# Attention in batches of two steps with sums closed every eight, and the shared expert in three fp32r products with long weight runs

**Trace summary.** The page is one execution under the profiler, slowest core; times in us unless marked ns, Lnnn a source line. Parts: engine busy times, 40 slices in busy tenths (PEclk is TensorE's granted clock), DMA queues, the critical chain, the costliest instruction groups (busy, mean ns, idle before and its releaser), DMA issues. The chain is left out here.

```text
span 2515.9 us, 33772 instructions
## 1 busy us (share of the span) xinstructions
PE 2260.2 (90%) x12573; PEld 1146.9 (46%) x12573; DVE 1612.5 (64%) x1817; ACT 1342.6 (53%) x1720; POOL 388.9 (15%) x306
## 2 busy tenths in 40 slices
PE   5999969999999999999999999959869999999990
PEld 3788843333333333333333333324447555555550
DVE  3443318999989999898998989937876122221222
ACT  2333328888888888888888888803321222222220
POOL 0000001200112001110012110133300122222220
PEclk7999979999999999999999999979979999999995
DMA  5444367400563005630056300077730999999977
GB/s 197 169 168 184 147 182 145 85 6 16 108 127 81 10 11 112 127 81 10 5 113 132 81 10 6 1 222 232 227 132 23 342 331 338 332 341 339 331 252 276
DMA packets 226688, 379.34 MB, mean 151 GB/s; under 512 B 25008, under 2 KB 107984, under 8 KB 226576
## 3 DMA queue, kind: packets, MB, share of 16 engines
q1 hardware_dynamic: 205264, 316.91, 42.2%
q0 software_dynamic: 17088, 52.54, 7.3%
q10 hardware_dynamic: 4224, 8.39, 0.9%
HBM read 292.01 MB, written 85.74 MB: 150 GB/s over the span
## 5 line engine op out<-in xcount | busy, mean ns | idle before, releaser
L651 ACT ACTIVATE at_w<-s_ps 128x1024 f32<-128x1024 f32 (+3 forms) x1152 | 1043.0, 954 | 235.1 <-PE s_ps L727 227.8
L685 DVE TENSOR_TENSOR at_acc<-at_acc,at_w 128x2048 f32<-128x2048 f32 (+1 forms) x480 | 1022.0, 2129 | 62.6 <-POOL at_w L708 16.1
L727 PE MATMUL s_ps<-at_q_stack,at_k_stack 128*128 128x512 f32 (+3 forms) x2304 | 663.7, 408 | 22.1 <-DMA at_vals<-v_scratch 22.1
L742 PE MATMUL num_ps<-at_w,at_vals 128*32 128x512 f32 (+3 forms) x4608 | 576.3, 572 | 59.8 <-POOL at_w L708 39.7
L727 PEld LDWEIGHTS s_ps<-at_q_stack,at_k_stack 128*128 128x128 f32 x2304 | 378.4, 189 | 533.0 <-ACT at_w L651 415.0
L708 POOL TENSOR_SCALAR_AFFINE_SELECT at_w<-at_w 128x512 f32<-128x512 f32 x128 | 183.9, 1449 | 1230.9 <-ACT at_w L651 1230.4
L742 PEld LDWEIGHTS num_ps<-at_w,at_vals 128*32 128x32 f32 x4608 | 95.2, 108 | 260.7 <-issue 175.3
L1386 POOL DMA_INDIRECT acc_scratch<-e_y,e_to_rows x64 | 92.1, 1438 | 372.9 <-DMA acc_scratch<-e_y,e_to_rows 139.8
L685 DVE TENSOR_TENSOR at_acc<-at_w 128x2048 f32<-128x2048 f32 (+1 forms) x48 | 105.6, 2199 | 48.3 <-ACT at_w L651 48.3
L291 DVE SCALAR_TENSOR_TENSOR f_parts<-proj_ps,f_parts 128x512 fp32r<-128x512 f32 x64 | 44.2, 691 | 132.0 <-ACT f_parts L235 131.8
L1059 PE MATMUL d_y_ps<-d_woT,d_oT 128*128 128x512 f32 x256 | 115.2, 605 | 10.5 <-POOL d_oT L885 10.5
(11 more groups left out here) (193 smaller groups left out, 2196.6 us busy)
## 6 DMA issues: line engine op xcount, KB each, us to landing
at_k_stack<-k_scratch SPq DMA_DIRECT2D x128, 256.0 KB, 5.1
at_q_stack<-q_scratch SPq DMA_DIRECT2D x128, 256.0 KB, 8.1
first_wg<-in_L_ffn_w_gate_dram SPq DMA_DIRECT2D x16, 1536.0 KB, 7.6
first_wu<-in_L_ffn_w_up_dram SPq DMA_DIRECT2D x16, 1536.0 KB, 11.4
first_wd<-in_L_ffn_w_down_dram SPq DMA_DIRECT2D x16, 1536.0 KB, 11.1
e_wg<-in_L_ffn_w_gate_dram SPq DMA_DIRECT2D x16, 1536.0 KB, 7.6
e_wu<-in_L_ffn_w_up_dram SPq DMA_DIRECT2D x16, 1536.0 KB, 11.4
e_wd<-in_L_ffn_w_down_dram SPq DMA_DIRECT2D x16, 1536.0 KB, 12.3
```

The lines of the kernel that those rows point to most:

```text
L651: nc.scalar.activation(w[:, step % 4, 2 * half:2 * half + 2, q0:], s_ps[:, pair_banks(step, half), q0:], ACT.Relu, bias=SHIFT).then_inc(re ...
L685: nc.vector.tensor_tensor(total, prev, w[:, step % 4, :, q0:], ALU.add).then_inc(added, 1)
L727: last = nc.tensor.matmul(s_ps[:, banks.start + n, q0:], kst[:, h, j * P:(j + 1) * P], qst[:, i % 4, h, q0:], start=True, stop=True)
L742: last = nc.tensor.matmul(num[h * HD:(h + 1) * HD, q0:], vals[:, j, h * HD:(h + 1) * HD], w[:, step % 4, h, q0:], start=(j == 0), stop=last_j)
```

**Old kernel.**

| what | value |
|---|---|
| time, median of 3 | 2517.22 us |
| the profiled execution's own time, and its span | 2517.55 us, 2515.9 us |
| busy over the span: PE, DVE, ACT, POOL | 2260.2, 1612.5, 1342.6, 388.9 us |
| 900 to 1400 us (attention): PE, DVE, ACT busy | 475.93, 452.89, 414.68 us of 500 |
| 2200 to 2300 us (experts): PE busy, DMA share, rate | 98.25 us, 1.00, 342 GB/s |
| matmul group of the shared down product (L1144), 24 tiles | 69.7 us |

**Task.**

```python
h = layernorm(x) * (1 + ca) + sa                 # x: (1, 4096, 512)
q, k, v = proj(Wq), proj(Wk), proj(Wv)           # 16 heads of 32
w = where(causal, relu(q @ k.T * scale + 0.1), 0)
w = w / (sum(w, -1) + 1e-6)
x = x + ga * ((w @ v) @ Wo.T)
h = layernorm(x) * (1 + cb) + sb
top_vals, top_idx = top_k(h @ w_router.T, 4)     # 64 experts, 64 slots each
y = silu(x_ec @ w_gate) * (x_ec @ w_up) @ w_down # per expert, 512 -> 384 -> 512, added by weight
shared = silu(h @ w_sh_gate) * (h @ w_sh_up) @ w_sh_down
out = x + gb * (experts + shared)
```

**Modification.** The attention plan emits both score halves of two steps, then the value products of the two steps before; sums are closed every 8 steps. The shared expert splits activations and weights into a high and a low fp32r part and sums three products; its gate and up products run over 512 columns (the first two groups of four tiles) or 256 columns (twelve groups of two tiles, spread over 30 expert pairs as "u" and "t" items). A partition's rows of the expert weights are now neighbours in memory. The expert loop is unrolled in the program; index copies ahead of the indirect transfers go.

```diff
-CHUNK = 16
+CHUNK = 8
 def attention_plan(NT):
+    for batch in range(len(steps) // 2 + 8):
+        now, before = steps[2 * batch:2 * batch + 2], steps[2 * batch - 2:2 * batch] if batch else []
+        for g, i, j in now:
+            plan += [("s", g, i, j), ("t", g, i, j)]
...
+        for g, i, j in before:
+            plan.append(("p", g, i, j))
...
+        for g, i, j in now:
+            plan.append(("a", g, i, j))
+            if ends_chunk(i, j):
+                later(batch + 2, "d", g, i, j // CHUNK)
...
+THREE = ((0, 0), (1, 0), (0, 1))
+def gate_up_products(nc, gu, sh, h, f):
+    for j in range(2):
+        for n, (a, m, k) in enumerate((a, m, k) for a, m in THREE for k in range(KT)):
+            yield nc.tensor.matmul(gu[:, j, :], sh[a][:, j, k, f * P:(f + 1) * P], h[m][:, k, :],
+                                   start=(n == 0), stop=(n == len(THREE) * KT - 1))
+def down_products(nc, ps, hid, dn, t):
+    for n, (a, m, f) in enumerate((a, m, f) for a, m in THREE for f in range(FT)):
+        yield nc.tensor.matmul(ps, hid[m][:, f, t * P:(t + 1) * P], dn[a][:, f, :], start=(n == 0),
+                               stop=(n == len(THREE) * FT - 1))
...
 def load_pair(...):
-        sp.dma_start(w[:, :, :, :], src[bass.ds(n * 2, 2), :, :].rearrange("e (k p) i -> p e k i", p=P)
+        sp.dma_start(w[:, :, :, :], src[2 * n:2 * n + 2, :, :].rearrange("e (p k) i -> p e k i", p=P)
-    sp.dma_start(wd[:, :, :, :], w_down[bass.ds(n * 2, 2), :, :].rearrange("e (f p) c -> p e f c", p=P)
+    sp.dma_start(wd[:, :, :, :], w_down[2 * n:2 * n + 2, :, :].rearrange("e (p f) c -> p e f c", p=P)
...
 experts_part, TensorE:
+            for n in range(NS):
+                early, beside = items_of(n)
+                if early[0]:
+                    products, count, _, ready = begin(*early)
+                    some(products, count).then_inc(ready, 1)
...
+                if beside[0]:
+                    products, count, late, ready = begin(*beside)
+                    some(products, count - late)
...
 dense_part, once, before its loop:
+            nc.scalar.copy(sh[0][:, :, :, :], gate_up).then_inc(sh_hi, 1)
+            nc.scalar.copy(dn[0][:, :, :], down).then_inc(sh_hi, 1)
+            pool.tensor_tensor(sh[1][:, :, :, :], gate_up, sh[0][:, :, :, :].bitcast(F32), ALU.subtract
+            pool.tensor_tensor(dn[1][:, :, :], down, dn[0][:, :, :].bitcast(F32), ALU.subtract).then_inc(sh_lo, 1)
```

More of the change, by code:

```diff
@@ L41, in wait_apart, with every @@
     eng.sem_inc(passed, 1)
+def every(row, step, first):
+    return row.rearrange("p (n s) -> p n s", s=step)[:, :, first]
 def chained(eng, sem, base=0):
@@ L375, in turn_columns @@
                 for k in range(KT):
-                    last = nc.tensor.transpose(turned[:, n % 2, k * P:(k + 1) * P],
-                                               rows[:, m, k * P:(k + 1) * P], ident[:, :])
+                    part = rows[:, m, k * P:(k + 1) * P] if m in (SA, CA) else every(rows[:, m, :], KT, k)
+                    last = nc.tensor.transpose(turned[:, n % 2, k * P:(k + 1) * P], part, ident[:, :])
                 last.then_inc(turned_ready, 1)
@@ new lines, in attention_plan, with later @@
+    steps = [(g, i, j) for g in range(NG) for i in range(NT) for j in range(TB * (i + 1))]
+    plan, due = [], {}
+    def later(batch, *entry):
+        due.setdefault(batch, []).append(entry)
+    for batch in range(len(steps) // 2 + 8):
+        now, before = steps[2 * batch:2 * batch + 2], steps[2 * batch - 2:2 * batch] if batch else []
+        for g, i, j in now:
+            plan += [("s", g, i, j), ("t", g, i, j)]
+            nxt = g * NT + i + 2
+            if j == 0 and nxt % NT > 1 and nxt < NG * NT:
+                plan.append(("l", nxt // NT, nxt % NT, 0))
+            if i + 1 == NT and g + 1 < NG and j in (TB + 3, 2 * TB + 3):
+                plan.append(("l", g + 1, j // (2 * TB), 0))
+        for g, i, j in before:
+            plan.append(("p", g, i, j))
+            if j == TB * (i + 1) - 1:
+                plan.append(("n", g, i, 0))
+        for g, i, j in now:
+            plan.append(("a", g, i, j))
+            if ends_chunk(i, j):
+                later(batch + 2, "d", g, i, j // CHUNK)
+            if j == TB * (i + 1) - 1:
+                later(batch + 2, "e", g, i, 0)
+                later(batch + 4, "c", g, i, 0)
+                later(batch + 7, "r", g, i, 0)
+        plan += due.pop(batch, [])
@@ L495, in ends_chunk @@
+    return plan
 def ends_chunk(i, j):
     return (j + 1) % CHUNK == 0 or j + 1 == TB * (i + 1)
[L500 to L509, removed]
@@ L548, in attention @@
             adds_upto[g, i, j] = adds_in_plan
+    chunks_upto = [g * sum(-(-TB * (n + 1) // CHUNK) for n in range(NT)) + sum(
+        -(-TB * (n + 1) // CHUNK) for n in range(i + 1)) for g in range(NG) for i in range(NT)]
     def adds_for(g, i, j):
@@ L1147, in shared_out, with some, gated @@
+def down_products(nc, ps, hid, dn, t):
+    for n, (a, m, f) in enumerate((a, m, f) for a, m in THREE for f in range(FT)):
+        yield nc.tensor.matmul(ps, hid[m][:, f, t * P:(t + 1) * P], dn[a][:, f, :], start=(n == 0),
+                               stop=(n == len(THREE) * FT - 1))
+def some(products, count):
+    for _ in range(count):
+        last = next(products)
+    return last
 def shared_out(nc, h2T, tile, ps):
     return nc.scalar.copy(h2T[:, bass.ds(tile, 1), :].rearrange("p n c -> p (n c)"), ps)
-def gated(nc, hidden, ps, done):
-    done(nc.vector.scalar_tensor_tensor(hidden[:, :], hidden[:, :], 1.0, ps[:, 0, 0:FI], ALU.add, ALU.mult))
-    return nc.vector.tensor_tensor(hidden[:, :], ps[:, 1, 0:FI], hidden[:, :], ALU.mult)
+def gated(nc, hidden, gate, up, done):
+    done(nc.vector.scalar_tensor_tensor(hidden, hidden, 1.0, gate, ALU.add, ALU.mult))
+    return nc.vector.tensor_tensor(hidden, up, hidden, ALU.mult)
@@ new lines, in rows_of_group, with high_of_group, low_of_group @@
+def rows_of_group(h2T, first, tiles, k):
+    return h2T[:, first:first + tiles, k * P:(k + 1) * P]
+def high_of_group(nc, h, h2T, first, tiles, k):
+    return nc.scalar.copy(h[0][:, k, :].rearrange("p (t q) -> p t q", t=tiles), rows_of_group(h2T, first, tiles, k))
+def low_of_group(eng, h, h2T, first, tiles, k):
+    high, low = (part[:, k, :].rearrange("p (t q) -> p t q", t=tiles) for part in h)
+    return eng.tensor_tensor(low, rows_of_group(h2T, first, tiles, k), high.bitcast(F32), ALU.subtract)
@@ L1205, in _, with rest_of_group, rest_of_hidden @@
         def _(pool):
+            def rest_of_group(g):
+                if g:
+                    pool.wait_ge(gu_ready, FT * g)
+                for k in range(KT):
+                    pool.wait_ge(high, KT * g + k + 1)
+                    low_of_group(pool, h[g], h2T, TB * g, TB, k).then_inc(low, 1)
+            def rest_of_hidden(u):
+                g, f = divmod(u, FT)
+                pool.wait_ge(hid_hi, u + 1)
+                pool.tensor_tensor(hid[g][1][:, f, :], whole[:, u % 2, :], hid[g][0][:, f, :].bitcast(F32),
+                                   ALU.subtract).then_inc(hid_lo, 1)
             done = chained(pool, consts)
@@ L1208, in _ @@
             done(pool.tensor_copy(spare[:, :], sparei[:, :]))
+            rest_of_group(0)
+            for u in range(FT - 1):
+                rest_of_hidden(u)
+            rest_of_group(1)
+            for u in range(FT - 1, GROUPS_FIRST * FT):
+                rest_of_hidden(u)
         @block.sync
@@ L1227, in out, with high_parts, tanh, high_hidden @@
                 shared_out(nc, h2T, n, y_ps[:, n % 2, :]).then_inc(y_copied, 1)
[L1229 to L1234, removed]
-                                     scale=0.5).then_inc(tanh_ready, 1)
-                if n >= 1:
-                    out(n - 1)
-            out(SHARED_FIRST - 1)
+            def high_parts(g):
+                for k in range(KT):
+                    high_of_group(nc, h[g], h2T, TB * g, TB, k).then_inc(high, 1)
+            def tanh(u):
+                act.wait_ge(gu_ready, u + 1)
+                if u >= 2:
+                    act.wait_ge(hid_lo, u - 1)
+                nc.scalar.activation(whole[:, u % 2, :], gu_ps[:, u % 2, 0, :], ACT.Tanh,
+                                     scale=0.5).then_inc(tanh_ready, 1)
+            def high_hidden(u):
+                g, f = divmod(u, FT)
+                act.wait_ge(whole_ready, u + 1)
+                nc.scalar.copy(hid[g][0][:, f, :], whole[:, u % 2, :]).then_inc(hid_hi, 1)
+            high_parts(0)
+            tanh(0)
+            high_parts(1)
+            high_hidden(0)
+            tanh(1)
+            high_hidden(1)
+            tanh(2)
+            high_hidden(2)
+            tanh(3)
+            out(0)
+            out(1)
+            high_hidden(3)
+            out(2)
+            out(3)
+            for u in range(4, GROUPS_FIRST * FT):
+                tanh(u)
+                high_hidden(u)
+            for n in range(TB, TB * GROUPS_FIRST):
```

(155 more changed lines are left out.)

238 lines of the change are left out of this document (102 added, 136 removed).

**After the run.** New time over old: 1.0081, so slower.

The changed kernel takes 2543.14 us (median of 19 runs, 2521.1 to 2557.3) where the kernel before takes 2518.42 (19 runs, 2514.95 to 2526.18): ratio 1.0081, 95% interval 1.0063 to 1.0099, slower by 0.8%. Its times also spread over 36 us, three times as far as before. The profiled execution is one of the quicker ones: 2528.44 us, span 2526.8, so 10.9 us of the 24.7 can be read from it.

| mark in the trace | before, us | after, us | change of this stage |
|---|---|---|---|
| last value copy of attention | 1636.52 | 1665.20 | +28.7 |
| slot lists begin | 1874.48 | 1914.59 | +11.4 |
| first gather of the experts | 1943.53 | 1986.51 | +2.9 |
| last expert rows scaled | 2451.67 | 2461.53 | -33.1 |
| last sum begins | 2470.47 | 2481.26 | +0.9 |

What follows compares the result with a forecast made beforehand. Attention was taken as bound closely by TensorE, VectorE and ScalarE, the experts by TensorE and the DMA engines. 2517 - 45 - 20 - 8 + 3 = 2447 us, 8 times in 10 between 2385 and 2500.

Steps and rivals of the forecast that it cites:

- The shared expert: Experts: three products per shared tile instead of 5.55 us gate and up and 2.9 down, some 0.8 us less per tile, 20 us.
- The batches of two steps: Attention: a full step falls from 2.19 to about 2.11 us, 0.08 us for each of 576 steps, 45 us gained.
- The turns between score products and value products: Attention, TensorE: a turn there and back estimated at 0.4 us; halving them would bring a step to about 2.05 us.
- The closing products: Attention: one more per 16 steps, TensorE +0.06 us a step, while one add fewer takes VectorE to 2.05.
- The prediction's strongest way to slower: Batches gain nothing as ScalarE and TensorE wait, 32 closing products cost 34 us, 256-column products cost 31: about 2580; slower 0.08.
- Its other part: Experts: a 256-column product takes 0.19 us, its weight load's length, adding 1.3 us for each of 24 tiles, 31 us.
- The long weight runs: Experts: longer runs let the DMA engines, at share 1.00, move faster; only so can the 20 us gain come out.
- The slot lists: Shared products 512 columns wide beside the slot lists: gain of perhaps 8 us, until VectorE's rounds and small transfers set the end.
- Splitting the shared weights: Ahead of the output projection: splitting the shared weights once adds about 3 us.

**Why the prediction was wrong.**

The main cause of the slower kernel is the order of the work in attention: in a batch of two steps the fourth score half stands ahead of the value products and waits for the first relu of its own batch. The attention part alone, in the kernel before, takes 2550.85 us for 2520.74: 30.1 us more. With only the fourth half put behind the first step's value products it takes 2488.35.

The rest of the change gains 32.5 us (2487.12 for 2519.61) if the weights keep their old layout, and the long weight runs, with the columns that the transposes then take, cost 27.0 of that (2514.11). By the medians 30.1 - 32.5 + 27.0 = 24.6 us, and the changed kernel was measured 24.7 us slower. That it fits to 0.1 us is luck, as the times with long runs spread over 22 and 36 us. Of the distance to the forecast some 75 us are attention's (45 gained in the forecast, 30.1 lost) and some 20 the rest's (25 gained in the forecast, 5.5 measured).

- **The batches of two steps** were to bring a full step from 2.19 to 2.11 us and 45 us in all. This step failed by its sign. The prediction saw that the fourth score half must wait for the first relu of its batch, and took this for a loss that leaves a gain. In fact it closes a ring, in which each waits for the one before: first scores, first relu, fourth scores, value products, next first scores. TensorE stands 0.27 us and ScalarE 0.67 us in each full batch, which takes 4.44 us where two steps took 4.24. With the fourth half moved and nothing else changed, the full batch took 4.24 us, and TensorE's waits for relus in attention fell from 96.0 to 7.2 us. The turns between score products and value products, which the batches halve and which were priced at 0.4 us for there and back, were worth little: the full batch less its 0.27 us wait is 4.17 us, 0.07 under two steps. The prediction also had no term for the 59 us that the value products of the kernel before waited in attention, mostly for GpSimd's masks. The batches nearly remove them, and so batches closed every 16 steps come out even (2522.40 us for 2520.74).
- **The closing products** were priced at +0.06 us of a step on TensorE against one add less on VectorE. In the batches nothing hides them: 28.5 us for 32 (2550.85 us for 2522.40). In the old order the same 32 cost 5.9 us. They come 48 times in 576 steps in the kernel before, one in 12 and not one in 16 as the prediction has it, which changes its 2.19 by 0.01 alone. The prediction's strongest way to slower had the batches gain nothing because the engines wait for each other, and 34 us for the closing products: that is about what attention did. Its other part, 256-column products at 0.19 us, did not come.
- **The shared expert** was to gain 0.8 us for each of 24 tiles, 20 us. The direction was right and the gain too small: a 256-column product takes 0.12 us and not 0.15, so gate and up take 4.6 us for a tile, turns included, against 5.55. The down products take 2.3 us against 2.7; the 2.9 of the prediction is a sum in which products that overlap count each. That is some 32 us for 24 tiles. With short runs the profiled stage of the experts, from the first gather to the last scaled rows, took 463.0 us for 508.1, 45 us less; the other 13 were not taken apart. The whole part, index copies and loop included, gained 32.5 us, as the stages ahead of the experts grew by 11 us.
- **The long weight runs** were said to be what lets that gain come out, since the DMA engines stood at share 1.00. This was wrong. TensorE set the pace (most pairs with a shared tile took 17.1 us), a share of 1.00 was no limit, and with short runs the engines went from 342 to 371 GB/s as TensorE went faster. What the faster pace uncovered is another chain: GpSimd's two indirect adds per pair, one after the other. They land 6.4 us after issue beside short runs and 7.1 beside long ones; the gathers 6.2 and 7.2. With long runs the chain needs 14.9 us for a pair from 2000 to 2300 us, past TensorE's 14.3; from 2300 us TensorE waits for gathers, and the times spread. With short runs it needs 14.6, and TensorE's products wait for one gather, 0.9 us: the margin is small. That the long packets delay the small ones is argued from landing times and one exchange of layout, which also changed the columns that the transposes take, about 3 us, and the layout of the shared weights. The Trainium skill, "DMA: Bandwidth & Descriptors", section "Queues, rings and completion order", says that each DMA engine goes round its queues and changes only at the end of a packet. The later landings would fit that if the packets grow with the runs, but no run here shows the order in which an engine takes its packets. The Trainium skill, "Perfetto Trace Analysis", section 'What "DMA-bound" means', says that for a kernel held by the DMA engines large descriptors are what matters. Here the weights' stream held nothing, and the change to longer runs cost 27 us.
- **The slot lists** were to gain 8 us and took 2.9 more (69.0 to 71.9 us). The products are quicker, but the second group of four tiles waits for GpSimd's low parts (3.70 us among its gate and up products, 3.99 ahead of its down products), and its down products stand between the finished list and the first gather: 17.1 us after the list's transpose, where it was 5.3. After the 3.99 us the granted clock was 0.50, TensorE's lower level (1.2 GHz), for 5 us, and three down products took 1.28 us where later ones took 0.68.
- **Splitting the shared weights** was priced at 3 us. The stage of the output projection and router grew by 11.4 us in the profiled execution: GpSimd subtracts the low parts for 6.81 and 3.43 us ahead of its next loads, which are issued 65.9 us after the end of attention where it was 47.9. Most of it is not the layout: with the old layout and attention put back the stage still grew by 8.7 us (246.6 for 238.0), with long runs by 13.3, each in a single execution. What else the 8.7 hold was not taken apart.

The range, 2385 to 2500 us, was too low as a whole: it had no room for an attention that loses.

**What to carry to other kernels.**

When work is batched, follow one buffer round the ring: if the last piece of a batch needs the first piece's buffer, put other work between the two, or the batch's engines take turns. A DMA share near 1.00 beside a compute engine with a steady period does not tell which of the two is the limit; change the load of one and see. And before speeding up an engine that sets the pace, look for serial chains of small transfers just under that pace.

**What the runs showed of the hardware.**

- The fp32r products of 512 columns went every 0.23 us beside the slot lists (0.91 us for four), those of 256 columns every 0.12; a weight load of about 0.2 us for each product did not show in either.
- Going from 1536 and 2048 to 6144 bytes a run cut the packets of the expert stage from 92150 to 31466 without raising the rate (349 and 351 GB/s from 1980 to 2430 us); indirect transfers beside the longer ones landed 0.7 to 1.0 us later.
- Halving the changes between fp32r scores and fp32 value products saved about 0.07 us in 4.2, by the batch less its wait (an estimate).
- After TensorE had stood 3.89 us for a late gather, the granted clock was 0.50 for the next 5 us, its lower level (1.2 GHz), and four 256-column products took 0.86 us instead of 0.48.
- Four transposes that take every fourth column went in 0.50 us, with neighbouring columns in 0.41; their weight loads took 209 and 140 ns on average.
